# Layer weights loaded in small transfers at other places in the queue; the layer norms of a transformer layer cut into separate steps, with GpSimd normalising

## The edit

The three loads of the query, key and value weights per layer become eight, one for each pair of heads, issued one after each pair's moves of the layer's last item. The output weights are loaded in two halves, after the moves of pairs 0 and 2 of the layer's first item. The other parameters come in three transfers in place of eight: the five rows of the layer norms and of the second bias as one, the first feed-forward weights together with their bias, and the second feed-forward weights; they go out after the moves of pairs 0, 1 and 2 of the layer's second item, where before they went out together ahead of that item. The issuing loop has the second item written out. Pieces 0, 1 and 2 of the first norm move from step 10 to steps 10, 11 and 12, those of the second from 26 and 27 to 26, 27 and 28. The subtract and multiply of both norms goes from VectorE (pieces 3 and 8) to GpSimd at steps 14 and 30.

```diff
@@ -71,9 +71,9 @@
     step_of = {key: n for n in range(STEPS) for key in FILLS_AT[n]}
 
 
-    FINISH = {0: 10, 1: 10, 2: 10, 3: 12, 4: 23, 7: 26, 5: 26, 6: 27, 8: 28}
-    AFFINE = {0: 15, 1: 15, 2: 31, 3: 31}
-    RSTD_AT = {11: 0, 27: 1}
+    FINISH = {0: 10, 1: 11, 2: 12, 4: 23, 7: 26, 5: 27, 6: 28}
+    AFFINE = {4: 14, 0: 15, 1: 15, 5: 30, 2: 31, 3: 31}
+    RSTD_AT = {13: 0, 29: 1}
     FIRST, FIRST_ON = places([("kr", i) for i in range(L * PAIRS)] + [("c", 0), ("k", 0), ("q", 0), ("v", 0)], 0)
     BODY, BODY_ON = places([key for keys in FILLS_AT for key in keys], len(FIRST) % 2)
     END, END_ON = places([("h1", 0)] + [("f1", f) for f in range(FT)] + [("f2", 0), ("f2", 1)], 0)
...
@@ -95,7 +95,7 @@
     NOWHERE = 2.0 ** 17
     THRESHOLDS = NT * P // GT
     LNP = 5
-    LOADS_O = 8
+    LOADS_O = 3
 
     ctx = ExitStack()
     with ctx:
...
@@ -304,12 +306,9 @@
             sp.dma_start(WM[:, :], wmod_d).then_inc(ld_c, 16)
             sp.dma_start(X[:, :].rearrange("p (t d) -> p t d", d=D), xt).then_inc(ld_x, 16)
 
-            w_parts = (0, P), (P, 5 * P), (5 * P, HD)
-
-            def load_w(l, i):
-                n, m = w_parts[i]
-                sp.dma_start(WQKV[:, :].rearrange("p (t n) -> p t n", t=3)[:, :, n:m],
-                             wqkv_d[l].rearrange("d (t n) -> d t n", t=3)[:, :, n:m]).then_inc(ld_w[i], 16)
+            def load_w(l, p):
+                sp.dma_start(WQKV[:, :].rearrange("p (t n) -> p t n", t=3)[:, :, bass.ts(p, P)],
+                             wqkv_d[l].rearrange("d (t n) -> d t n", t=3)[:, :, bass.ts(p, P)]).then_inc(ld_w[p], 16)
 
             def load_kr(l, p):
                 sp.dma_start(KR[:, p % 2, :], kr_d[l, :, p, :]).then_inc(ld_kr[p % 2], 16)
@@ -317,26 +316,31 @@
             def load_terms(l, p):
                 sp.dma_start(CRP[0:P:32, p % 2, :].bitcast(F32), terms_d[l, p]).then_inc(ld_t[p % 2], 16)
 
-            def load_wo(l):
-                sp.dma_start(WO[:, :, :], wo_d[l].rearrange("(a p) d -> p a d", p=P)).then_inc(ld_wo, 16)
-
-            def load_o(l):
-                sp.dma_start(WF1[:, :], wf1_d[l]).then_inc(ld_o, 16)
+            def load_wo(l, half):
+                r = slice(half * (PAIRS // 2), (half + 1) * (PAIRS // 2))
+                sp.dma_start(WO[:, r, :], wo_d[l].rearrange("(a p) d -> p a d", p=P)[:, r, :]).then_inc(ld_wo[half], 16)
+
+            def load_ln(l):
+                sp.dma_start(LN[:, :, :].rearrange("p n d -> p (n d)"), ln_d[l].partition_broadcast(P)).then_inc(ld_o, 16)
+
+            def load_f1(l):
+                sp.dma_start(WP[:, PAIRS * D:PAIRS * D + DF + FT], wf1_d[l]).then_inc(ld_o, 16)
+
+            def load_f2(l):
                 sp.dma_start(WF2[:, :, :], wf2_d[l].rearrange("(a p) d -> p a d", p=P)).then_inc(ld_o, 16)
-                sp.dma_start(BF1[:, :], bf1_d[l]).then_inc(ld_o, 16)
-                for n, row in enumerate((ln1g_d, ln1b_d, ln2g_d, ln2b_d)):
-                    sp.dma_start(LN[:, n, :], row[l].partition_broadcast(P)).then_inc(ld_o, 16)
-                sp.dma_start(LN[:, 4, :], bf2_d[l].partition_broadcast(P)).then_inc(ld_o, 16)
 
             sp.dma_start(RT, rt_d).then_inc(ld_rt, 16)
             sp.dma_start(WR, wr_d.rearrange("l d n -> d l n")).then_inc(ld_r, 16)
             sp.dma_start(U[:, :], u_d).then_inc(ld_k, 16)
             sp.dma_start(UV, uv_d.rearrange("a n -> (a n)").partition_broadcast(P).rearrange("p (a n) -> p a n", a=2)
                          ).then_inc(ld_k, 16)
-            for i in range(3):
-                load_w(0, i)
-            load_wo(0)
-            load_o(0)
+            for p in range(PAIRS):
+                load_w(0, p)
+            for i in range(2):
+                load_wo(0, i)
+            load_ln(0)
+            load_f1(0)
+            load_f2(0)
 
             half = PAIRS // 2
             for l in range(L):
...
@@ -393,32 +397,35 @@
                     if p in after:
                         after[p]()
 
-            def next_w(l, it, i):
-                wait_alone(sp, fill_ok, fills_before(it) + (i and BODY["v", (4, LAST)[i - 1]][0]))
-                load_w(l, i)
+            def next_w(l, it, p):
+                wait_alone(sp, fill_ok, fills_before(it) + (p and BODY["v", p][0]))
+                load_w(l, p)
 
             def clear(rows):
                 sp.dma_start(rows.rearrange("(p h) c -> p (h c)", p=P), ZERO[:, :]).then_inc(clear_out, 16)
 
-            def next_wo(l, it):
-                wait_alone(sp, o_ok, it + 1)
-                load_wo(l)
-
-            def next_o(l, it):
-                wait_alone(sp, h2_ok, it + 2)
-                load_o(l)
+            def next_wo(l, it, half):
+                if half == 0:
+                    wait_alone(sp, fill_ok, fills_before(it))
+                else:
+                    wait_alone(sp, o_ok, it + 1)
+                load_wo(l, half)
+
+            def next_ln(l, it):
+                wait_alone(sp, h2_ok, it + 1)
+                load_ln(l)
 
             sp.wait_ge(ident_ok, 4)
             with sp.Fori(0, L) as l:
                 it = sp.snap(l * B)
-                load_item(l, it, l, {2: lambda: next_wo(l, it)})
-                next_o(l, it)
-                with sp.Fori(1, B - 1) as b:
+                load_item(l, it, l, after={0: lambda: next_wo(l, it, 0), 2: lambda: next_wo(l, it, 1)})
+                it1 = sp.snap(l * B + 1)
+                load_item(l, it1, l, after={0: lambda: next_ln(l, it1), 1: lambda: load_f1(l), 2: lambda: load_f2(l)})
+                with sp.Fori(2, B - 1) as b:
                     load_item(l, sp.snap(l * B + b), l)
-                it = sp.snap(l * B + (B - 1))
+                it3 = sp.snap(l * B + (B - 1))
                 nl = sp.snap((l + 1) & (L - 1))
-                load_item(l, it, nl, after={1: lambda: next_w(nl, it, 0), 4: lambda: next_w(nl, it, 1)})
-                next_w(nl, it, 2)
+                load_item(l, it3, nl, after={p: (lambda p=p: next_w(nl, it3, p)) for p in range(PAIRS)})
 
             sp.wait_ge(turn_ok, ITEMS * STEPS + 2)
             sp.wait_ge(pv_ok, ITEMS * PAIRS + 1)
...
@@ -510,9 +517,17 @@
                     last = nc.gpsimd.tensor_scalar(pr, pr, RC[:, n % 4, h:h + 1], 1.0, ALU.mult, ALU.mult)
                 last.then_inc(prob_ok, 1)
 
-            def affine(n, it, slot, params):
+            def affine(n, it, slot, params, roots):
 
                 y, z = Y[:, :, :], Z[:, :, :]
+                if n >= 4:
+                    part = (y, z)[n - 4]
+                    wait_alone(pool, rstd_ok, roots + (n - 3))
+                    for t in range(KT):
+                        last = nc.gpsimd.tensor_scalar(part[:, t, :], part[:, t, :], MV[:, t, 0:1], RS[:, t:t + 1],
+                                                       ALU.subtract, ALU.mult)
+                    last.then_inc((yn_ok, zn_ok)[n - 4], 1)
+                    return
                 a = LN[:, n, :].unsqueeze(1).to_broadcast([P, KT, D])
                 if n == 0:
                     wait_alone(pool, ld_o, params)
@@ -556,7 +571,7 @@
                         rstd(it * 2 + 2 + RSTD_AT[n], KT)
                     for i in AFFINE:
                         if AFFINE[i] == n:
-                            affine(i, it, slot, params)
+                            affine(i, it, slot, params, it * 2 + 1)
             probs(STEPS - 1, (ITEMS - 1) * STEPS)
 
             def row(b, i):
@@ -579,8 +594,8 @@
                 nc.gpsimd.tensor_tensor(hs[b], hs[b], row(b, 0), ALU.add).then_inc(norm_ok, 1)
 
             rstd(2 * L * B + 3, KT)
-            for i in range(2):
-                affine(i, ITEMS, B - 1, (L + 1) * (16 * LOADS_O))
+            for i in (4, 0, 1):
+                affine(i, ITEMS, B - 1, (L + 1) * (16 * LOADS_O), ITEMS * 2 + 2)
 
             pool.wait_ge(o_ok, ITEMS + 1)
             nc.gpsimd.memset(ONES, 1.0).then_inc(const_ok, 1)
@@ -602,8 +617,8 @@
             for b in range(B - 1):
                 copies(b)
             rstd(2 * L * B + 4, KT)
-            for i in range(2, 4):
-                affine(i, ITEMS, B - 1, (L + 1) * (16 * LOADS_O))
+            for i in (5, 2, 3):
+                affine(i, ITEMS, B - 1, (L + 1) * (16 * LOADS_O), ITEMS * 2 + 2)
             rstd(2 * L * B + 5, KT)
             copies(B - 1)
             for b in range(B):
...
@@ -875,12 +890,6 @@
                     dve.wait_ge(o_ok, it + 1)
                     v.tensor_tensor(y, OAC[:, :], H[:, bass.ts(slot, S)], ALU.add).then_inc(o_in, 1)
                     wait_alone(dve, o_in, it + 2)
-                elif n in (3, 8):
-                    wait_alone(dve, rstd_ok, it * 2 + (2 if n == 3 else 3) + norms)
-                    for t in range(KT):
-                        part = (y, z)[n == 8][:, t * D:(t + 1) * D]
-                        last = v.tensor_scalar(part, part, MV[:, t, 0:1], RS[:, t:t + 1], ALU.subtract, ALU.mult)
-                    last.then_inc((yn_ok, zn_ok)[n == 8], 1)
```

(41 more changed lines are left out.)

## The computation

```python
for i in range(4):                     # layers; 16 heads of 64
    q, k, val = split(h @ W_qkv[i])
    AC = einsum('bqhd,bkhd->bhqk', q + u, k)
    BD = einsum('bqhd,khd->bhqk', q + v, r @ W_r[i])
    prob = softmax((AC + BD) / 8)
    vec = einsum('bhqk,bkhd->bqhd', prob, val)
    h = layer_norm(h + vec @ W_o[i], ln1_g[i], ln1_b[i])
    ff = relu(h @ W_ff1[i] + b_ff1[i]) @ W_ff2[i] + b_ff2[i]
    h = layer_norm(ff, ln2_g[i], ln2_b[i])
```

## Baseline

| what | value |
|---|---|
| measured time, median of 3 (lowest, highest) | 2132.97 us (2113.2, 2135.02) |
| profiled execution: time, span | 2136.45 us, 2134.7 us |
| TensorE matmuls busy | 1925.6 us (90%) |
| VectorE busy | 1563.0 us (73%) |
| ScalarE busy | 1400.8 us (66%) |
| GpSimd busy | 1320.5 us (62%) |
| DMA, mean rate over the span | 169 GB/s |

### Profiler output for the unedited kernel

One profiled execution on the slowest core, in us unless ns is written; L12 is line 12 of the kernel. 1 busy time (PEld: TensorE's weight loads), 2 busy tenths in 40 slices (PEclk: granted clock), 3 DMA queues, 4 the chain that ended last, 5 costly groups with the idle time before them and its releaser, 6 DMA issues. The chain is left out here.

```text
span 2134.7 us, 45454 instructions
## 1 busy us (share of the span) xinstructions
PE 1925.6 (90%) x12564; PEld 1191.9 (56%) x12564; DVE 1563.0 (73%) x2536; ACT 1400.8 (66%) x3319; POOL 1320.5 (62%) x1517
## 2 busy tenths in 40 slices
PE   7798989999898999999989999999999999947495
PEld 2455555655565655555555655565556565525395
DVE  5676768787777787877767787877787878756475
ACT  4575757777666776777667776767767777713185
POOL 1566656676666676766566666666666757653453
PEclk9899999999999999999999999999999999978698
DMA  8476767677767776777767776777686767761243
GB/s 313 110 184 156 188 143 186 162 192 178 194 159 185 177 183 167 181 186 173 196 149 190 167 187 163 193 174 193 163 191 162 187 167 186 193 151 39 68 125 95
DMA packets 168255, 360.57 MB, mean 169 GB/s; under 512 B 41591, under 2 KB 74462, under 8 KB 166928
## 3 DMA queue, kind: packets, MB, share of 16 engines
q1 hardware_dynamic: 165584, 358.39, 67.7%
q0 software_dynamic: 2496, 0.33, 0.1%
HBM read 70.50 MB, written 18.19 MB: 42 GB/s over the span
## 5 line engine op out<-in xcount | busy, mean ns | idle before, releaser
L689 ACT ACTIVATE PR<-SB,MIN 128x512 f32<-128x512 f32 x1024 | 695.9, 687 | 457.0 <-DVE MIN L898 454.6
L898 DVE TENSOR_REDUCE MIN<-SB 128x2 f32<-128x1024 f32 x512 | 622.3, 1215 | 349.8 <-PE SB L1232 347.0
L510 POOL TENSOR_SCALAR PR<-PR,RC 128x512 f32<-128x512 f32 x770 | 526.0, 698 | 505.2 <-DVE RC L903 504.9
L915 DVE STREAM_TRANSPOSE TR<-PR 128x1024 f32<-128x1024 f32 x514 | 629.1, 1224 | 35.0 <-DMA PT<-TR 24.1
L1245 PE MATMUL PVB<-PT,VV 128*64 128x256 f32 x4160 | 508.7, 387 | 9.6 <-DMA PT<-TR 9.5
L1245 PEld LDWEIGHTS PVB<-PT,VV 128*64 128x64 f32 x4160 | 278.8, 137 | 217.2 <-issue 105.8
L1232 PE MATMUL SB<-KH,QH 64*128 64x512 f32 x1024 | 257.8, 500 | 64.4 <-ACT PR L689 37.7
L1177 PE MATMUL PJ<-HTC,WQKV 128*128 128x512 f32 x516 | 264.1, 635 | 13.2 <-DVE F L920 12.4
L1232 PEld LDWEIGHTS SB<-KH,QH 64*128 64x128 f32 x1024 | 96.2, 184 | 303.5 <-issue 154.4
L689 ACT ACTIVATION_READ_ACCUMULATOR PR<-SB,MIN 128x1 f32 x1024 | 206.0, 201 | 0.0
L1232 PE MATMUL SB<-KH,QL 64*128 64x512 f32 x1024 | 204.2, 395 | 0.0
(11 more groups left out here) (187 smaller groups left out, 2320.0 us busy)
## 6 DMA issues: line engine op xcount, KB each, us to landing
PT<-TR SPq DMA_DIRECT2D x2064, 128.0 KB, 2.4
KK<-keys_of_positions SPq DMA_DIRECT2D x131, 256.0 KB, 2.7
keys_of_positions<-PT SPq DMA_DIRECT2D x8, 1024.0 KB, 5.5
PT<-in SPq DMA_DIRECT2D x23, 322.0 KB, 2.9
Y<-H SPq DMA_DIRECT2D x16, 256.0 KB, 2.9
WQKV<-in SPq DMA_DIRECT2D x5, 768.0 KB, 8.0
F<-expert_rows SPq DMA_DIRECT2D x23, 132.0 KB, 2.7
WQKV<-in SPq DMA_DIRECT2D x5, 576.0 KB, 5.1
```

The source lines that it names most:

```text
L510: last = nc.gpsimd.tensor_scalar(pr, pr, RC[:, n % 4, h:h + 1], 1.0, ALU.mult, ALU.mult)
L689: nc.scalar.activation(PR[:, n % 4, h, :], SB[n % 2][:, h * 512:h * 512 + 512], ACT.Exp, bias=MIN[:, n % 4, h:h + 1], scale=-1.0, accum_ou ...
L898: v.tensor_reduce(MIN[:, n % 4, :], SB[n % 2][:, :].rearrange("p (h s) -> p h s", h=2), AX_X, ALU.min).then_inc(min_ok, 1)
L915: v.transpose(TR[:, p % 2, :, :, q, :].rearrange("p j a r -> p a j r"), PR[:, n % 4, :, :].rearrange("p h (k j r) -> p (h k) j r", k=KT, r ...
```

## Expected

The prediction took TensorE to set the pace, so that the change pays only where TensorE waits. Its sum was 2133 - 22 (exponentials) - 8 (loads) + 5 (GpSimd) = 2108 us, range 2078 to 2136 us.

## On the chip

Run time went up by 5.6%.

The changed kernel took 2249.72 us (2246.78 to 2253.65), the kernel before 2133.99 us (2113.2 to 2140.6) beside it: a ratio of 1.056, 95% interval 1.049 to 1.064. It is slower by some 115 us, and the forecast of 2108 us (2078 to 2136) went the wrong way.

The account below looks back on a forecast made before the run.

Parts of the forecast that it names:

- It waits 37.7 us for ScalarE's exponentials, of which I expect 22 us back: TensorE's 45 short waits, read as VectorE's extra layer norm work before the next row minimum; 22 us gain expected.
- 3.4 us on GpSimd stand ahead of the low part of the queries; I charge 5 us: GpSimd's added normalising, 852 ns per instruction, delays the low queries at two steps per item; 5 us loss charged.
- The strongest counter-case: GpSimd's 3.4 us delay reaches TensorE beyond slack, 1.5 us at 32 places: about 2151 us; slower by over 1%: 0.13.
- The loads give back 8 us of 15: At four layer starts, TensorE does 3.8 us less work than in the next item; half of some 15 us expected back.

## Afterwards

### Why the prediction was wrong

**The main cause.** The change put GpSimd's part of the layer norm ahead of QL, the low part of the queries, in GpSimd's queue. TensorE's scores of the next pair of heads wait for QL, and it had no slack. In the middle of each of 16 items TensorE now stops for 4.7 us or more, 76.8 us in all, where 15 such stops took 17.4 us before. With the loads and only the first norm as changed, these 16 stops stood there and the other stops were as before; the kernel took 2196.63 us, 1.034 of the kernel before beside it, and the loads alone gave 0.9955. The second norm costs at the return of TensorE's loop over the items, where all 15 stops are over 5 us (85.5 us) and only 4 were before (39.0 us over all 15); with the loads and the second norm alone the kernel took 2180.64 us, 1.025. Which edit does it is shown at both places; by what mechanism, only in the middle. After one such stop in the middle the granted clock stood at 0.50 for some 3 us. In all TensorE's matmuls are busy 40.9 us longer.

**"It waits 37.7 us for ScalarE's exponentials, of which I expect 22 us back": the step that failed.** The forecast took the profile's name of the releaser for the cause. In 26 of these 45 waits, 31.2 us of the 37.7, TensorE restarts within 0.5 us after the end of QL in the timeline. At a middle of an item (809.1 us) and a return of the loop (758.2 us) the exponentials that the scores need, those of two steps earlier, had ended 2 us before. These were waits for GpSimd, at the two places of an item where the change adds work to GpSimd. The name has gone from the changed kernel's list, and 87.1 us for QL stand there. Relieving VectorE did remove the pieces that it carried, as said, but they were not what ended the waits.

**"3.4 us on GpSimd stand ahead of the low part of the queries; I charge 5 us".** The length was right: four instructions took 3.12 us. The charge was not. It supposed slack in front of QL which the kernel before did not have, since QL ended 0.33 us before TensorE's restart. With the same four instructions moved behind QL the kernel took 2173.62 us, 1.027 of the kernel before beside it where the change took 1.056, some 62 us less; the mid-item wait fell from 4.7 to 1.7 us.

**The strongest counter-case, 1.5 us at 32 places, 48 us, 2151 us.** It had GpSimd's delay reach TensorE in full, and it named the right places. In the middle of the items this is the mechanism, undersized: a stop grew by some 3.6 us, from 1.2 to 4.8 us. At the return the stops grew as well, to 5.7 us each, but they stayed as long with GpSimd's work behind QL.

**What the forecast left out.** The root moved from steps 11 and 27, where it stood behind the QL of the pair before, to steps 13 and 29, in front of the next pair's KL, one scaling and QL: another 1.04 us. With the normalising on VectorE again, and only the statistics and aggregation of the norms split over later steps and the root moved, the wait in the middle was 1.6 us, 0.5 us more than before the change, all the long returns stayed, and the kernel took 2191.03 us. The forecast also had no term for the return of the loop or for the clock.

**"The loads give back 8 us of 15": right in size, not in place.** With the loads alone the ratio to the kernel before is 0.9955 (0.9919 to 0.9991), about 10 us at 2115 us. The forecast looked for it in the item that opens a layer, which in the last layer went only from 114.30 to 113.63 us. The rows it read could not show a loss there: they hold as many TensorE instructions as the rows of the next item (355 and 354), and those ran in part at a lower granted clock (0.99 and 0.94 against 1.00), so their busy time is longer for the same work. The gain that was read is in the second item of that layer, 112.97 to 109.79 us, where the eight loads had gone out in a row ahead of that item's moves and TensorE's 2.7 us of waiting for moves are gone. The three long returns fewer (1 against 4 in one execution each) are part of the same difference, and how much of the gain they make is open.

**Not settled.** Why the return is long with the second norm as changed, some 47 us of stops. It is not QL being late: with root and normalising both behind QL the 15 long returns stayed, and the kernel took 2175.06 us. It is not GpSimd's normalising: they stayed with it on VectorE. In every kernel with more long returns than before, the statistics and the aggregation of the second norm stand one step later (27 and 28), the root two or more later, and VectorE no longer normalises at step 28; no run takes these three apart. Four idle VectorE additions at step 28 shortened 8 of the 15, and the same work at step 20 none.

### What to carry to other kernels

Before work goes to an engine with low busy share, follow that engine's own queue from the new instructions to the next result that the bounding engine waits for; the share says nothing about the order, and the same instructions behind that result cost some 62 us less here. Where the bounding engine waits for several semaphores, look up in the program which results it waits for, and compare the end of each with the restart before believing the named releaser: here QL ended 0.32 to 0.46 us before the restart, time after time, and at the places read the exponentials that were waited for were 2 us old. A stop of some 5 us cost more than its length here, since the clock that TensorE got after it was lower (0.50); after a stop of 1.15 us it was not.

### What was not expected of the hardware

**Loading code again at the return of a loop.** A long return (a stop of TensorE of over 4.5 us where its loop goes from one item to the next) goes with 9 transfers in q8, a queue that loads instructions: the ten kernels profiled have 24, 51, 78 and 150 transfers at 1, 4, 7 and 15 long returns, which is 15 + 9 for each. A transfer is 16.4 KB (2.46 MB over 150). In the items after a short return that queue moves nothing at all (none from 417 to 635 us in the kernel before, over a short return at 527.7 us). At its long return of 645.6 us the transfers start between 635 and 638 us, ahead of the stop, which begins at 640.0 us. The profile does not name the engine that the code is for; the reading that fits is that TensorE's loop of an item either stays on the engine or is loaded again in the next item, and then its first scores come only after a stop of 4.6 to 7.2 us. TensorE's part of the source is the same, and so is its count of matmuls (12564), with the loads alone (1 long return) and with the norm's pieces split and normalising on VectorE (15), so the length of the code alone does not decide it.

The Trainium skill, "Runtime: NRT & Kernel Launch", section "Instruction fetch mechanics", says that instructions are fetched in blocks of 16 KiB and that a taken branch to a block outside the ones held stalls until it has been fetched. The size of the transfers (16.4 KB) and the long stops here agree, and the runs add that the same branch can be free of it.

**VectorE beside a two-input instruction of GpSimd.** In the kernel after, the 128x4 instruction that feeds the root ran as long as GpSimd's addition that started with it:

```profile
351.01 1.27 POOL L497 TENSOR_TENSOR KK<-KK 128x512 f32<-128x512 f32 x1
351.02 1.29 DVE L888 TENSOR_SCALAR VE<-MV 128x4 f32<-128x4 f32 x1
```

It took 170 ns at its old step, where no GpSimd instruction ran beside it, and 1291 ns here: all 32 in the loop start within 0.02 us of such an addition and take 1.28 to 1.30 us. VectorE's next row minimum waited behind it.

The Trainium skill, "GPSIMD Engine Reference", section "1. Specifications", lists GpSimd's interfaces to SBUF as shared with VectorE, with contention for VectorE instructions in a two-port mode or with two SBUF inputs. This trace shows contention, 1.1 us for one instruction; whether this instruction, which reads one tensor, is in such a mode no run shows.
